# The v product of two window-attention layers, from one float32 product to three float32r products

### What does this kernel compute?

```python
h = _ln(x, ln1_g, ln1_b)
...
qkv = h @ qkv_w + qkv_b
...
q, k, v = (qkv[:, :, 0], qkv[:, :, 1], qkv[:, :, 2])
```

### What was edited?

v is formed from `xqT_high` and `xqT_low` with high and low parts of its weights, three float32r products per quarter of the tokens. `xnT` and ScalarE's copy into it are gone, as is VectorE's wait for that copy. The high and low weights are made once, in the setup, for v too. The waits that protect `xqT_high` and `xqT_low` now include v.

```diff
-        wqk_high = [sb(f"wqk_high{L}", [C + 1, 2 * QK[L]], f32r) for L in (0, 1)]
-        wqk_low = [sb(f"wqk_low{L}", [C + 1, 2 * QK[L]], f32r) for L in (0, 1)]
+        wqk_high = [sb(f"wqk_high{L}", [C + 1, QKVCOLS[L]], f32r) for L in (0, 1)]
+        wqk_low = [sb(f"wqk_low{L}", [C + 1, QKVCOLS[L]], f32r) for L in (0, 1)]
...
-        xnT = [sb(f"xnT{L}", [C + 1, ST]) for L in (0, 1)]
...
-                    pe.wait_ge(s_xe[f"A{L}"], x.count(1, 1))
+                    pe.wait_ge(s_xh[L], x.count(1, 1))
+                    pe.wait_ge(s_ql[L], x.count(1, 1))
...
                     for p in range(PAIRS):
-                        mm = pe.matmul(g[0:PT, p * VCOLS[L]:(p + 1) * VCOLS[L]], xnT[L][:, p * PT:(p + 1) * PT], wqkv[L][:, 2 * QK[L]:QKVCOLS[L]],
-                                       start=(p == 0), stop=(p == PAIRS - 1), skip_group_check=True)
+                        v_of_pair = g[0:PT, p * VCOLS[L]:(p + 1) * VCOLS[L]]
+                        high, low = (w[L][:, 2 * QK[L]:QKVCOLS[L]] for w in (wqk_high, wqk_low))
+                        tokens = slice(p * PT, (p + 1) * PT)
+                        pe.matmul(v_of_pair, xqT_high[L][:, tokens], high, start=(p == 0), stop=False, skip_group_check=True)
+                        pe.matmul(v_of_pair, xqT_high[L][:, tokens], low, start=False, stop=False, skip_group_check=True)
+                        mm = pe.matmul(v_of_pair, xqT_low[L][:, tokens], high, start=False, stop=(p == PAIRS - 1), skip_group_check=True)
                     mm.then_inc(s_v[L], 1)
...
                 if x.back().exists(ns):
                     act.wait_ge(s_q[L], x.back().count(1, 1))
                     act.wait_ge(s_k[L], x.back().count(1, 1))
+                    act.wait_ge(s_v[L], x.back().count(1, 1))
                 act.activation(xqT_high[L][0:C, :], ps[bank_of["xt" + n]][0:C, 0:ST], ACT.Copy).then_inc(s_xh[L], 1)
...
-                if n[0] == "A":
-                    if x.back().exists(ns):
-                        act.wait_ge(s_v[L], x.back().count(1, 1))
-                    act.activation(xnT[L][0:C, :], g, ACT.Copy).then_inc(s_xe[n], 1)
...
                 turned_high(s0, "A0")
-                turned(s0, "A0")
...
                 turned_high(s2, "A1")
-                turned(s2, "A1")
...
                     dve.wait_ge(s_xh[L], x.count(1, 1))
-                    dve.wait_ge(s_xe[f"A{L}"], x.count(1, 1))
                     if x.back().exists(ns):
                         dve.wait_ge(s_q[L], x.back().count(1, 1))
                         dve.wait_ge(s_k[L], x.back().count(1, 1))
+                        dve.wait_ge(s_v[L], x.back().count(1, 1))
```

More of the change, by code:

```diff
@@ L332, in unit_buffer @@
             return u + L * UNITS[0]
-        NZERO_FIRST, NZERO = 3, (6, 12)
+        NZERO_FIRST, NZERO = 2, (5, 10)
         NLASTROW, LASTROW_FROM = 13, 7
@@ L784, in turned @@
                 g = ps[bank_of["xt" + n]][0:C, 0:ST]
-                if n[0] == "A":
-                    if x.back().exists(ns):
-                        act.wait_ge(s_v[L], x.back().count(1, 1))
-                    act.activation(xnT[L][0:C, :], g, ACT.Copy).then_inc(s_xe[n], 1)
[L789 to L792, removed]
+                if x.back().exists(ns):
+                    act.wait_ge(s_f1[L], x.back().count(HCH, HCH))
+                act.activation(xnT_high[L][:, :], g, ACT.Copy).then_inc(s_xe[n], 1)
             def q_out(x, L):
@@ L961, in qkv_weights @@
                 done(dve.tensor_scalar(wqkv[L][:, 0:QK[L]], wqkv[L][:, 0:QK[L]], float(HD[L]) ** -0.5, None, ALU.mult))
-                done(dve.tensor_copy(wqk_high[L][:, :], wqkv[L][:, 0:2 * QK[L]]))
+                done(dve.tensor_copy(wqk_high[L][:, :], wqkv[L][:, :]))
                 done(dve.scalar_tensor_tensor(out=wqk_low[L][:, :], in0=wqk_high[L][:, :].bitcast(f32), scalar=-1.0,
-                                              in1=wqkv[L][:, 0:2 * QK[L]], op0=ALU.mult, op1=ALU.add), wait=False)
+                                              in1=wqkv[L][:, :], op0=ALU.mult, op1=ALU.add), wait=False)
             def fc2_products():
@@ L1194, in _ @@
         def _(pool):
-            fills = {L: ((xnT[L][C:C + 1, :], 1.0), (xqT_high[L][C:C + 1, :].bitcast(f32), 1.0), (xqT_low[L][C:C + 1, :].bitcast(f32), 0.0),
+            fills = {L: ((xqT_high[L][C:C + 1, :].bitcast(f32), 1.0), (xqT_low[L][C:C + 1, :].bitcast(f32), 0.0),
                          (kM[L][:, :, :], 0.0), (vM[L][:, :, :, :, :], 0.0), (oT[L][C:C + 1, :], 1.0)) for L in (0, 1)}
@@ L1309, in rest_of_setup @@
                 pool.wait_ge(s_xn["A0"], 2)
-                fill(1, 0, 6)
+                fill(1, 0, 5)
                 last_column(1)
@@ L1317, in _ @@
             pool.wait_ge(s_xn["A0"], 1)
-            fill(0, NZERO_FIRST, 6)
+            fill(0, NZERO_FIRST, 5)
             last_column(0)
```

### What did one profiled run look like?

The page is one execution under the profiler, slowest core; times in us unless marked ns, Lnnn a source line. Parts: engine busy times, 40 slices in busy tenths (PEclk is TensorE's granted clock), DMA queues, the critical chain, the costliest instruction groups (busy, mean ns, idle before and its releaser), DMA issues.

```text
span 870.6 us, 33521 instructions; the slowest of 8 cores (855.2 to 870.6 us)
## 1 busy us (share of the span) xinstructions
PE 848.6 (97%) x12431; PEld 760.2 (87%) x12431; DVE 695.4 (80%) x2497; ACT 719.4 (83%) x1548; POOL 436.3 (50%) x482
## 2 busy tenths in 40 slices
PE   8889999999999999999999999999999999999988
PEld 4568799998999999999999999998999999989866
DVE  7556788888888888888888888888888888886742
ACT  4447889897888899988888999888889999887763
POOL 6334456554555665556555554545455555442421
PEclk9799999999999999999999999999999999998999
DMA  4011011111111111111111111111111111110000
GB/s 115 23 30 31 23 36 46 43 43 41 37 38 37 43 46 41 45 45 41 36 36 39 45 45 41 46 41 37 34 38 47 46 40 39 36 36 24 24 24 15
DMA packets 69751, 34.21 MB, mean 39 GB/s; under 512 B 55830, under 2 KB 69272, under 8 KB 69592
## 3 DMA queue, kind: packets, MB, share of 16 engines
q1 hardware_dynamic: 69592, 32.08, 14.7%
HBM read 6.37 MB, written 4.82 MB: 13 GB/s over the span
## 4 chain that ended last, share of the span: by engine, by line
PE 89%; DVE 3%; issue 2%; ACT 2%; SPq 2%; DMA 1%; POOL 1%; DVEq 0%; ACTq 0%; POOLq 0%
PE ps L492 19%; PE ps L678 15%; PE ps L611 10%; PE ps L574 9%; PE ps L509 7%; PE ps L510 6%; PE ps L512 6%; PE ps L552 5%; PE ps L642 5%; PE ps L487 3%; PE ps L684 2%; DMA kM<-kT 1%; PE ps L563 1%; DVE shifted L1080 1%; DVE negmax L1069 1%
## 5 line engine op out<-in xcount | busy, mean ns | idle before, releaser
L1069 DVE TENSOR_REDUCE negmax<-ps 113x8 f32<-113x392 f32 x256 | 137.7, 559 | 31.1 <-PE ps L574 30.1
L843 ACT ACTIVATE probs<-shifted 113x392 f32<-113x392 f32 x256 | 128.8, 525 | 31.5 <-DVE shifted L1080 31.0
L1249 POOL TENSOR_TENSOR rstdA<-var_epsA,minus_half 98x4 f32<-98x4 f32 x64 | 74.5, 1164 | 148.1 <-DVE var_epsA L1028 148.1
L834 ACT ACTIVATE ps<-table 113x392 f32<-113x392 f32 x256 | 125.4, 509 | 28.1 <-DVE shifted L1080 25.5
L1080 DVE TENSOR_TENSOR shifted<-ps,negmax 113x392 f32<-113x392 f32 x256 | 139.5, 556 | 0.3
L851 ACT ACTIVATE probsT<-ps 98x392 f32<-98x392 f32 x256 | 116.7, 501 | 26.8 <-PE ps L492 26.8
L1278 POOL TENSOR_TENSOR hid_sq<-hid 128x392 f32<-128x392 f32 x96 | 78.0, 839 | 107.5 <-ACT hid L872 107.5
L492 PE MATMUL ps<-ident,probs 113*98 113x113 f32 x1024 | 127.7, 262 | 0.0
L492 PEld LDWEIGHTS ps<-ident,probs 113*98 113x98 f32 x1024 | 101.4, 129 | 21.6 <-ACT probsT L851 8.9
L1249 POOL TENSOR_TENSOR rstdM<-var_epsM,minus_half 98x4 f32<-98x4 f32 x64 | 64.5, 1008 | 111.2 <-DVE var_epsM L1028 111.2
L611 PEld LDWEIGHTS ps<-vM,probsT 98*49 98x49 f32 x4096 | 99.8, 125 | 12.8 <-issue 7.6
(11 more groups left out here) (112 smaller groups left out, 1867.8 us busy)
## 6 DMA issues: line engine op xcount, KB each, us to landing
kM<-kT SPq DMA_DIRECT2D x64, 85.8 KB
vM<-vA SPq DMA_DIRECT2D x128, 41.3 KB
vM<-vA SPq DMA_DIRECT2D x128, 38.3 KB
x_in<-in_x SPq DMA_DIRECT2D x32, 147.0 KB
kM<-kT SPq DMA_DIRECT2D x128, 36.8 KB
out_y<-y_out SPq DMA_DIRECT2D x32, 147.0 KB
tab<-in_tab SPq DMA_DIRECT2D x1, 392.0 KB, 4.2
par<-in_par SPq DMA_DIRECT2D x2, 152.5 KB, 6.4
```

The source lines that it names most:

```text
L834: act.activation(ps[bank_of[f"sc{L}{u}"]][0:SP, 0:UNIT_COLS], table_of(x, L, u), ACT.Copy).then_inc(s_sd[L], 1)
L843: act.activation(probs[:, buf, :], shifted[0:SP, buf, :], ACT.Exp).then_inc(s_ex[L], 1)
L1069: dve.tensor_reduce(negmax[:, unit_buffer(L, u), :], s, AX.X, ALU.max, negate=True).then_inc(s_mx[L], 1)
L1249: pool.tensor_tensor(rstd[n][:, :], var_eps[n][:, :], minus_half[:, :], ALU.pow).then_inc(s_rstd[n], 1)
```

### How long did it take before?

| | before |
|---|---|
| time, median of 3 runs | 871.7 us |
| profiled execution, its own time | 872.43 us |
| its span, slowest core | 870.6 us |
| PE busy | 848.6 us (97%) |
| PE weight loads busy | 760.2 us (87%) |
| ScalarE (ACT) busy | 719.4 us (83%) |
| VectorE (DVE) busy | 695.4 us (80%) |
| GpSimd (POOL) busy | 436.3 us (50%) |
| granted TensorE clock, by core | 0.984 to 1.0 |

### What was expected?

The prediction took TensorE as the bound: v adds 1.48 us in layer 1 and 1.37 in layer 0, 91 us over 32 strips; the copy counts nothing, a few us go into gaps, giving 958 us, range 868 to 970.

### Did it help?

The kernel now needs 1.3% more time.

| | before | after |
|---|---|---|
| time, median | 871.68 us (4 runs) | 882.75 us (4 runs) |
| ratio to before, 95% interval | 1 | 1.0132 [1.0086, 1.0178] |
| span of the slowest core | 870.6 us | 880.8 us |
| PE busy | 848.6 us | 862.8 us |
| ACT busy | 719.4 us | 696.5 us |

The kernel is 1.3% slower, 11 us, clear of the noise. Of the 86 us that were forecast most did not come.

The account below looks back on a forecast made before the run.

Parts of the forecast that it names:

- TensorE bounds the kernel, so v's change goes almost whole into the end: Whole kernel: PE holds 89% of the chain of waits, v alone 5%, so v's gain or loss reaches the end.
- A short one costs what a whole float32 product costs, 0.185 us: v's short float32r products, likeliest case: 1.48 us more in layer 1, 1.37 in layer 0, 91 us over 32 strips.
- two cycles per moving column: v's short float32r products: a case between the likeliest and the strongest opposing one, near 895 us; no chance of its own.
- The short products run at one cycle per column, and only the weight loads limit them: v's products, strongest opposing case: 67 ns a record, 0.80 us for twelve, 6 us more in all, 877 us; no own chance.
- ScalarE's copy counts for nothing: Removed ScalarE copy, 488 ns per layer and strip, 31 us in all: counted as nothing, ScalarE holding 2% of the chain.
- A few of them go into existing gaps of TensorE: TensorE's idle gaps: a few of the 91 us added by v vanish there, leaving 958 us.

Follow-up runs that it names:

- two products: The changed kernel without v's product of high activations and low weights, 8 float32r records per layer instead of 12: 867.25 us, 0.9940 of the kernel before.

### Why was the prediction wrong?

**The main cause of the measured outcome.** v went from four float32 products of two records each to twelve float32r products of one record each, per strip and layer, and each of the twelve records costs 87 ns on TensorE, a cost set by its 98 stationary token columns and read here as the time to load them; its 100 or 108 moving weight columns would stream in an estimated 45 ns, at one cycle each and 2.4 GHz. With the moving columns cut from 100 to 28 the spacing stayed at 87 ns; with the stationary columns cut from 98 to 64 it fell to 58 ns. So v takes 1.06 and 0.99 us in the place of 0.74 and 0.69, 0.62 us more per round, and the round, from one v of layer 1 to the next, grew from 24.54 to 25.16 us. With v in float32 again and the rest of the change kept, the kernel took 868.07 us in the place of 882.75.

The Trainium skill, "TensorE: Matmul & The Clock Gate", section "LDWEIGHTS (loading the stationary operand)", states that a load takes about its columns divided by 1.2 in ns, not depending on the contraction. By that an estimate for 98 and 64 columns is 82 and 53 ns; the traces show 87 and 58, a few ns more, and a step of 29 ns for 34 columns where the rule gives 28. The trace agrees with the rule's slope.

**"TensorE bounds the kernel, so v's change goes almost whole into the end": right for the round, half right for the end.** TensorE's share of the chain was 89% and is 93%, and the steady round moved by v's 0.62 us. Of the 19.8 us that 32 rounds make, the slowest core shows 10.2; the last step below says where the rest went.

**"A short one costs what a whole float32 product costs, 0.185 us": the step that failed.** It was an assumption; the rows showed float32r only at 392 columns. Measured: 0.087 us, under half. With 48 or 32 stationary columns and 108 moving ones a record even took 51 ns, well under the 90 ns of two cycles per column at 2.4 GHz, so being short does not cost a float32r product half its rate. The forecast rise of 91 us came from this term alone; with v as measured it is 19.8 us. The prediction also named two cycles per moving column as a middle case, near 895 us. That gives about the same rise for v, some 22 us, so the time alone could not refute it; the cut columns did.

**"The short products run at one cycle per column, and only the weight loads limit them", put as the rival: the mechanism that the runs bear out, short in its size.** It took 67 ns a record from four matmul records with 98 stationary columns and one moving column that hold 0.27 us of the chain. Their weight loads were the rows to read. The timeline of the loads in the kernel before, for the same four (start us, us, what):

```profile
448.23 0.43 PEld L684 LDWEIGHTS ps<-mean_w,hid_ss 128*98 128x98 f32 x4
```

One load lasts 167 ns by the table of groups, so four that end after 0.43 us start (0.43 - 0.167) / 3 = 88 ns apart. The chain gave the group less, probably because the first load had run under the products ahead of it. By this reading twelve records take 1.06 us, and v's rise is 0.32 and 0.37 us in the two layers, 0.68 per strip against the measured 0.62; the rival's sum had 0.06 and 0.11. That the rival's 877 us lies near the measured 882.75 is in good part luck: it had 6 us for v where v took 19.8, and about half of these did not reach the slowest core.

**"ScalarE's copy counts for nothing": right in this kernel.** With the three products and the copy put back the kernel took 884.02 us, against 882.75 without it, within their intervals. With the shorter v it is not so plain. Float32 v without the copy took 0.9938 [0.9911, 0.9965] of the time of the kernel before, which is float32 v with the copy: about 5 us less on the slowest core (that v also leaves out the low part of the activations and the wait for it; its lengths stay 0.74 and 0.69 us). Cores whose granted clock was 1.000 show nothing of these 5 us: their spans were 858.9 us in the mean with the copy (4 cores) and 858.4 without (8 cores). The mean granted clock over all cores was 0.992 with the copy and 0.995 without. So what the missing copy brought went with a higher clock; why the clock was higher is not shown. On the slowest core the two parts of the change therefore don't add:

| ratio to the kernel before | float32 v | three float32r products |
|---|---|---|
| with the copy | 1 | 1.0123 |
| without the copy | 0.9938 | 1.0132 |

**"A few of them go into existing gaps of TensorE": right in kind, but the gaps gave less than the 5 us allowed, and the clock gave more.** Of 19.8 us the slowest cores' spans show 880.8 - 870.6 = 10.2. Two parts of the rest can be read. First, gaps: TensorE's waits between 95 and 800 us came to 3.9 us before and 1.3 us after. Before, 1.5 of them were two waits, at 434 and 607 us, for the kM transfers, which carry layer 0's k to the scores. The lists before and after (us in total, times, longest):

```profile
PE ps L574 <- DMA kM<-kT: 1.5, 2, 1.0
PE ps L510 <- issue: 1.1, 1, 1.1
PE ps L611 <- issue: 0.5, 1, 0.5
PE ps L563 <- ACT ps L834: 0.4, 1, 0.4
PE ps L487 <- ACT vA L816: 0.4, 1, 0.4
```

```profile
PE ps L491 <- issue: 0.7, 1, 0.7
PE ps L486 <- ACT vA L816: 0.4, 1, 0.4
PE ps L567 <- ACT ps L834: 0.2, 1, 0.2
```

All eight cores waited for the kM transfers before. With the three products none does, with ScalarE's copy and without it; with a short v all eight do in float32, and six of eight with two products. So the longer v covers these transfers. Which part of it does was not separated: with layer 0's v at full length and layer 1's shortened, four of eight cores wait for them again, 0.2 to 0.3 us.

Second, the clock: the mean granted clock of the slowest core was 0.984 before and is 0.990 after. From the list of cores after the change:

```profile
core 1: 873.6 us, clock 0.998
...
core 7: 880.8 us, clock 0.990
```

A mean of 0.984 is 1.2 GHz in the place of 2.4 for 27 of 870.6 us, which by an estimate costs half of that, 14 us, where TensorE has work all the time; 0.990 costs 9 us. That is 5 us back, in single executions. Between 95 and 800 us the low stretches follow waits of TensorE, on these two cores. In the kernel before, the stretch from 212 to 216 us, behind a wait of 0.5 us, had a granted clock of 0.57, and the one from 780 to 790 us, with a wait of 1.05 us in it, 0.66. After the change there is one, 0.83 from 540 to 550 us, with a wait of 0.7 us. Not every wait is followed by one: around the kM waits of 0.56 and 0.99 us at 434 and 607 us the clock stayed at 1.00.

Cores that ran at a granted clock of 1.000 leave the clock out of the comparison: before, four of them took 856.9 to 862.0 us, in the mean 858.9; after the change three took 873.0 to 875.9 us, in the mean 874.7. So at an equal clock the change costs some 16 us, 1.8%, of the 19.8. The 4 us that lack there are a little more than the 2.6 us of waits that the slowest cores lost; the rest of them was not itemised. What else the slowest core was spared, some 6 us, fits the 5 us of clock. That the longer v keeps the clock up is not shown, and it cannot be the whole: the mean over all cores was 0.992 in the kernel before and 0.995 to 0.996 in the kernels with float32 v without the copy, with two products, and with three products, with the copy and without.

### What carries over to other kernels?

Price a product like v's by three readings: the stream of its moving columns, the load of its stationary ones, and the spacing of starts in a row of its like; the largest of them counts, once per record. Take the row from products of the same kind: the attention's products with the probabilities, 49 stationary and 50 moving columns, alternate between two ranges of output rows, and 64 of them take 1.58 us in the kernel before (450.84 to 452.42 us), 25 ns each, half of the 51 ns seen here with 48 stationary columns. Splitting one float32 product into three float32r ones goes from two records to three, so by an estimate from these numbers it can gain only where the moving side is long (at 392 columns a float32r record took 0.18 us, near one cycle per column) and loses where both records are already held by the load, as with 98 stationary and 100 moving columns. And an added stretch on the limiting engine need not cost its full length on the slowest core: look for waits behind it that it will cover, and compare cores of equal clock to see what the change itself costs.

### What did the hardware show unexpectedly?

Float32 products of 100 columns were at the load's floor already: eight records in 0.69 us are 86 ns each, as much as a float32r record of 28 columns with the same 98 stationary ones. So float32 and float32r records cost the same there, and only their number counts; the kernels with eight of either kind, both without the copy, took 868.07 and 867.25 us. With 108 columns a float32 record took a little more (0.74 / 8 = 92 ns, where float32r took 87); two cycles per column at 2.4 GHz would be 90 ns, so an estimate puts this down to the stream, which no run isolated.
